# Graph network kernel: the last sums by target over two steps, a third tile buffer, smaller packets, and puts in another order

**Trace summary.** The page is one execution under the profiler, slowest core; times in us unless marked ns, Lnnn a source line. Parts: engine busy times, 40 slices in busy tenths (PEclk is TensorE's granted clock), DMA queues, the critical chain, the costliest instruction groups (busy, mean ns, idle before and its releaser), DMA issues.

```text
span 15027.4 us, 89264 instructions
## 1 busy us (share of the span) xinstructions
PE 5663.0 (38%) x33607; PEld 2601.8 (17%) x33607; DVE 4613.1 (31%) x6087; ACT 2849.3 (19%) x2186; POOL 6297.2 (42%) x6251
## 2 busy tenths in 40 slices
PE   0000000065656622222276577541014413505765
PEld 0000000055532200000022122111014311102222
DVE  4556400044410100000000199202138800036970
ACT  0111000000000000000000199201026600056960
POOL 5555677655520177777600000217677066201000
PEclk5555555555568855555588699775557656657987
DMA  5444320077789811111188855672235324834558
GB/s 186 163 165 164 53 41 21 26 288 287 283 330 409 331 36 43 44 44 44 47 346 358 319 192 184 226 301 90 62 103 204 152 73 175 328 137 141 183 189 377
DMA packets 747820, 2685.47 MB, mean 179 GB/s; under 512 B 195960, under 2 KB 405995, under 8 KB 664792
## 3 DMA queue, kind: packets, MB, share of 16 engines
q1 hardware_dynamic: 517666, 2380.87, 41.3%
q0 software_dynamic: 213744, 171.80, 4.7%
q10 hardware_dynamic: 16070, 128.24, 2.1%
HBM read 1913.69 MB, written 766.75 MB: 178 GB/s over the span
## 4 chain that ended last, share of the span: by engine, by line
another core or an unknown queue 38%; DMA 14%; PE 12%; ACT 11%; issue 10%; DVE 9%; ACTq 4%; DVEq 2%; POOL 1%; SPq 0%; POOLq 0%
DMA arena<-cells_w 8%; PE ps L626 5%; ACT arena L763 4%; ACTq L762 4%; ACT arena L761 3%; DMA arena<-cells_c 2%; PE ps L941 2%; DVE arena L558 2%; DMA arena<-cells_t 2%; ACT arena L1823 1%; PE ps L920 1%; DVE arena L830 1%; PE ps L914 1%; DMA arena<-a_edges 1%
## 5 line engine op out<-in xcount | busy, mean ns | idle before, releaser
L626 PE MATMUL ps<-arena 128*32 128x400 f32 (+2 forms) x12200 | 2608.9, 717 | 3021.7 <-issue 1579.4
L626 PEld LDWEIGHTS ps<-arena 128*32 128x32 f32 (+1 forms) x12200 | 708.6, 153 | 4916.4 <-issue 3210.1
L789 PE MATMUL ps<-arena 128*33 128x400 f32 x6400 | 1213.7, 526 | 572.3 <-DVE arena L780 571.0
L437 POOL DMA_INDIRECT cells_c<-arena x832 | 869.1, 1045 | 1147.2 <-DVEq L202 875.0
L644 DVE COPY carry<-ps 64x128 f32<-64x128 f32 (+1 forms) x5 | 1.5, 296 | 4052.0 <-PE ps L626 4052.0
L437 POOL DMA_INDIRECT sorted<-arena x832 | 806.6, 969 | 596.4 <-issue 308.6
L434 POOL DMA_INDIRECT arena<-t_kv,idx x832 | 803.3, 965 | 567.1 <-DMA idx<-in_src 317.5
L437 POOL DMA_INDIRECT cells_t<-arena x832 | 892.3, 1073 | 272.6 <-issue 272.6
L437 POOL DMA_INDIRECT xd<-arena x832 | 887.3, 1066 | 257.5 <-issue 253.4
L437 POOL DMA_INDIRECT cells_w<-arena x832 | 858.9, 1032 | 281.7 <-issue 281.7
L434 POOL DMA_INDIRECT arena<-t_a,arena x832 | 811.3, 975 | 304.6 <-issue 304.6
(11 more groups left out here) (515 smaller groups left out, 8741.4 us busy)
## 6 DMA issues: line engine op xcount, KB each, us to landing
arena<-cells_w SPq DMA_DIRECT2D x250, 3200.0 KB, 17.4
arena<-cells_c SPq DMA_DIRECT2D x100, 3200.0 KB, 18.1
cells_w<-arena SPq DMA_DIRECT2D x50, 3200.0 KB
cells_c<-arena SPq DMA_DIRECT2D x50, 3200.0 KB
cells_t<-arena SPq DMA_DIRECT2D x50, 3200.0 KB
arena<-cells_c SPq DMA_DIRECT2D x100, 1600.0 KB, 6.6
arena<-cells_t SPq DMA_DIRECT2D x50, 3200.0 KB
arena<-cells_t SPq DMA_DIRECT2D x100, 1600.0 KB, 6.6
```

Source lines behind the costliest of these rows:

```text
L437: return pool.indirect_dma_start(table, bass.IndirectOffsetOnAxis(ap=index, axis=0), source, None)
L626: mm = pe.matmul(bank[base + k][g * f:(g + 1) * f, 0:m], rows_of, tile[:, g * width + at:g * width + at + m], start=first, stop=last, skip ...
L789: last = pe.matmul(bank[4 * kind + 2 * h + c][64 * g:64 * g + 33, 0:400], own[:, t, :], moving[:, at:at + 400], start=t == 0, stop=t == NT ...
```

**Timings so far.**

- time, median of 3 runs: 15018.03 us (14886.34 to 15205.72)
- profiled execution, its own time: 15029.16 us
- its span: 15027.4 us
- mean granted clock of TensorE, share of full speed: 0.631
- busy: TensorE, VectorE, ScalarE, GpSimd: 5663.0, 4613.1, 2849.3, 6297.2 us
- puts of tables c and t, beside layers 3 to 5: 5194 to 7475 us
- puts into XD, first and last start: 11177.1 and 12914.4 us
- loads of the sums by target, first and last issue: 13127.5 and 13476.1 us

**Reference program.**

```python
def gcn(h, W, b):
    h = h @ W
    return jax.ops.segment_sum(h[s] * coef, t, num_segments=n) + b
...
layers = [(W1, b1, g1w, g1b, g1a), (W2, b2, g2w, g2b, g2a), (W3, b3, g3w, g3b, g3a), (W4, b4, g4w, g4b, g4a), (W5, b5, g5w, g5b, g5a)]
...
h1 = jax.ops.segment_sum((h @ W_encK.T + b_encK)[src], dst, num_segments=n)
K = _mlp3(h1, K_w0, K_b0, K_w1, K_b1, K_w2, K_b2)
ue = (h @ W_p1.T + b_p1)[src] + (h @ W_p2.T + b_p2)[dst]
U = _mlp3(ue, U_w0, U_b0, U_w1, U_b1, U_w2, U_b2)
E_new = jax.ops.segment_sum(K[src] * U, dst, num_segments=n)
...
dHdx = jax.grad(get_H)(x)
```

**Change tried.** The tiles of graph layers 3 to 5 use three buffers; the sorted edges, now three floats each, and what is computed from them lie outside the third buffer, and are read only once layer 3's own features are made. Tiles of table w are asked for in packets of at most 6400 bytes, before 25600. In the puts into XD, the reload of a buffer is asked for after eight of the 16 puts of a chunk, and the fetch of the sums by source comes after chunk 22, before after chunk 16; the pacing of dh1's tiles follows. The sums by target run over two steps with two sets of buffers, VectorE turns half of each step's rows, and the rows are asked for on ScalarE's queue.

```diff
-        SORTED = dram("sorted", (EP + 2, 4))
+        SORTED = dram("sorted", (EP + 2, 3))
...
-        E4 = region(12800, 4 * (J + 2))
-        EQS, EQD, SUM_C = region(16136, J + 1), region(16970, J + 1), region(17804, J)
-        INTS = region(16136, J).bitcast(I32)
+        E3 = region(22400, 3 * (J + 2))
+        EQS, EQD, SUM_C = region(32932, J), region(35428, J), region(33764, J)
...
-        DM, DOUT = region(41188, 2048), [region(19200, 2048), region(32100, 2048)]
+        DM, DOUT = [region(41188, 2048), region(34148, 2048)], [region(19200, 2048), region(32100, 2048)]
+        DMASK = [ps[:, b * 1024:b * 1024 + 32 * CJ] for b in range(2)]
...
-        DENSE = [("gcn1", 3, NT + 1), ("gcn2", 3, NT + 1), ("gcn3", 2, NT + 1), ("gcn4", 2, NT + 1), ("gcn5", 2, NT + 1),
+        DENSE = [("gcn1", 3, NT + 1), ("gcn2", 3, NT + 1), ("gcn3", 3, NT + 1), ("gcn4", 3, NT + 1), ("gcn5", 3, NT + 1),
...
-                sp.dma_start(TILE[b], source, max_dma_last_dim=4 * NR).then_inc(S[f"tile{b}"], 16)
+                sp.dma_start(TILE[b], source, max_dma_last_dim=NR if table == "w" else 4 * NR).then_inc(S[f"tile{b}"], 16)
...
             act.wait_ge(S["sorted"], 16 * J)
-            e4 = E4.rearrange("p (j k) -> p j k", k=4)
+            act.wait_ge(S["fm_made"], STEP["nm3"] + 7)
+            e4 = E3.rearrange("p (j k) -> p j k", k=3)
...
-            begin(dve, carry[:, 0:64], MASK)
-            with dve.Fori(0, IT) as it:
-                for b in range(2):
-                    await_prepared(dve, "dsum", it, b)
-                    dve.sem_inc(S[f"free{b}"], 1)
-                    scan(dve, MASK, DM, 64, carry).then_inc(S["scanned"], 1)
-                    dve.drain()
+            begin(dve, carry[:, 0:64], *DMASK)
+
+            def half_turned(k):
+
+                dve.wait_ge(S[f"loaded{k % 2}"], LOADED["dsum"] + LOADS["dsum"] * (k // 2 + 1))
+                if k >= 2:
+                    dve.wait_ge(S["dsum_out"], k - 1)
+                dve.tensor_copy(by_feature(DM[k % 2], 32), rows(DX[k % 2], 64).rearrange("p j f -> p f j")[:, 0:32, :])
+
+            half_turned(0)
+            for k in range(2 * IT):
+                b = k % 2
+                dve.wait_ge(S["prepared"], PREPARED["dsum"] + k + 1)
+                dve.drain()
+                dve.sem_inc(S[f"free{b}"], 1)
+                scan(dve, DMASK[b], DM[b], 64, carry, goes_on=firsts[b][:]).then_inc(S["scanned"], 1)
+                if k + 1 < 2 * IT:
+                    half_turned(k + 1)
+                dve.drain()
...
-            with act.Fori(0, IT) as it:
-                for b in range(2):
-                    prepare_act(act, "dsum", OD, it, b, (DM, 64), MASK, 32, DX[b])
-                    act.wait_ge(S[f"stored{b}"], it * 16 + STORED["dsum"])
-                    finish_act(act, "dsum", it, b, 64, R[64], DM, DOUT[b])
+
+            def rows_act(k):
+                b = k % 2
+                act.wait_ge(S[f"free{b}"], FREE["dsum"] + k // 2 + 1)
+                act.dma_start(rows(DX[b], 64), by_edge(XD)[:, step(k), :]).then_inc(S[f"loaded{b}"], 16)
+
+            def before_scan_act(k):
+                b = k % 2
+                act.wait_ge(S["scanned"], SCANNED["dsum"] + max(1, k))
+                act.copy(by_feature(DMASK[b], 32)[:, :, 1:CJ],
+                         OD.same[:, k * CJ + 1:(k + 1) * CJ].unsqueeze(1).broadcast_to([P, 32, CJ - 1]))
+                act.copy(firsts[b][:], OD.same[:, k * CJ:k * CJ + 1])
+                act.wait_ge(S[f"loaded{b}"], LOADED["dsum"] + LOADS["dsum"] * (k // 2 + 1))
+                act.copy(by_feature(DM[b], 32, 32), rows(DX[b], 64).rearrange("p j f -> p f j")[:, 32:64, :]).then_inc(S["prepared"], 1)
+
+            def after_scan_act(k):
+                b = k % 2
+                act.wait_ge(S["scanned"], SCANNED["dsum"] + k + 2)
+                act.wait_ge(S[f"stored{b}"], STORED["dsum"] + 16 * (k // 2))
+                act.copy(rows(DOUT[b], 64), turned(DM[b], 64)).then_inc(S["dsum_out"], 1)
+                act.drain()
+                act.dma_start(by_edge(R[64])[:, step(k), :], rows(DOUT[b], 64)).then_inc(S[f"stored{b}"], 16)
+
+            for b in range(STAGES):
+                act.wait_ge(S[f"given{b}"], 256 * len(range(b, 52, STAGES)))
+            rows_act(0)
+            rows_act(1)
+            before_scan_act(0)
+            before_scan_act(1)
+            for k in range(2 * IT):
+                if k + 2 < 2 * IT:
+                    rows_act(k + 2)
+                after_scan_act(k)
+                if k + 2 < 2 * IT:
+                    before_scan_act(k + 2)
...
             for c in range(52):
-                if c + 2 < 52:
-                    load(c + 2)
                 pool.wait_ge(S[f"to_give{c % STAGES}"], 16 * (c // STAGES + 1))
                 for j in range(16):
+                    if j == 8 and c + 2 < 52:
+                        load(c + 2)
                     put(pool, XD, at_d[:, 16 * c + j:16 * c + j + 1],
                         GS[c % STAGES][:, j * 64:(j + 1) * 64]).then_inc(S[f"given{c % STAGES}"], 16)
-                if c == 16:
+                if c == 22:
                     ends_pool(pool, "umlp", OS, P, HD)
...
-                c = 20 + t * 30 // NT
+                c = 26 + t * 24 // NT
                 sp.wait_ge(S[f"given{c % STAGES}"], 256 * (c // STAGES + 1))
 
             tiles_sp(sp, "dh1", "t", amid_puts)
-            for b in range(STAGES):
-                sp.wait_ge(S[f"given{b}"], 256 * len(range(b, 52, STAGES)))
-            for step in range(2 * IT):
-                it, b = step // 2, step % 2
-                sp.wait_ge(S[f"free{b}"], FREE["dsum"] + it + 1)
-                at = slice(step * CJ, step * CJ + CJ)
-                sp.dma_start(rows(DX[b], 64), by_edge(XD)[:, at, :]).then_inc(S[f"loaded{b}"], 16)
```

More of the change, by code:

```diff
@@ L239, in build @@
         starts = region(18700, NT)
-        SDWE = region(39836, 4 * J)
+        SDE = region(40668, 3 * J)
         pos_q = region(43164, J + GROUP).bitcast(I32)
@@ L957, in sort_pool @@
                     pool.wait_ge(S["places_made"], c // GROUP + 3)
-                put(pool, SORTED, pos_q[:, GROUP + c:GROUP + c + 1], SDWE[:, 4 * c:4 * c + 4]).then_inc(S["sorted"], 16)
+                put(pool, SORTED, pos_q[:, GROUP + c:GROUP + c + 1], SDE[:, 3 * c:3 * c + 3]).then_inc(S["sorted"], 16)
         def network():
@@ L1069, in cells_dve @@
             dve.wait_ge(S["sorted_read"], 16 * 5)
+            apart = sums[:, 8:10]
             dve.memset(ONES_J, 1.0)
@@ L1072, in cells_dve @@
             dve.tensor_scalar(INT2, E_I2, PITCH - 1, None, ALU.bitwise_and)
-            e4 = E4.rearrange("p (j k) -> p j k", k=4)
[L1074 to L1077, removed]
+            e4 = E3.rearrange("p (j k) -> p j k", k=3)
+            here, before = slice(1, J + 1), slice(0, J)
+            dve.tensor_tensor(EQS, e4[:, here, 0], e4[:, before, 0], ALU.is_equal)
+            dve.tensor_tensor(EQD, e4[:, here, 1], e4[:, before, 1], ALU.is_equal)
+            dve.tensor_tensor(apart, e4[:, J, 0:2], e4[:, J + 1, 0:2], ALU.not_equal)
             dve.tensor_copy(edge_keys[:, 0:1], e4[:, 1, 0:1])
@@ L1082, in cells_dve @@
             dve.drain()
-            dve.tensor_copy(OS.same[:], EQS[:, 0:J])
+            dve.tensor_copy(OS.same[:], EQS)
             dve.tensor_tensor(EQD, EQD, EQS, ALU.mult)
@@ L1086, in cells_dve @@
             dve.drain()
-            dve.tensor_tensor_scan(SUM_C, EQD[:, 0:J], ONES_J, 0.0, ALU.mult, ALU.add)
-            dve.tensor_tensor_scan(LEAD, EQD[:, 0:J], LAST_J, 1.0, ALU.mult, ALU.add)
-            dve.tensor_scalar(INTS, E_I2, 13, None, ALU.arith_shift_right)
+            dve.tensor_tensor_scan(SUM_C, EQD, ONES_J, 0.0, ALU.mult, ALU.add)
+            dve.tensor_tensor_scan(LEAD, EQD, LAST_J, 1.0, ALU.mult, ALU.add)
+            dve.tensor_scalar(cell_d, E_I2, 13, None, ALU.arith_shift_right)
             dve.drain()
@@ L1093, in cells_dve @@
             ready(dve, "run_ends")
-            dve.tensor_scalar(LAST_J, EQD[:, 1:J + 1], -1.0, 1.0, ALU.mult, ALU.add)
-            dve.tensor_scalar(DUMP_S, INTS, float(DUMP), None, ALU.add)
+            dve.tensor_scalar(LAST_J[:, 0:J - 1], EQD[:, 1:J], -1.0, 1.0, ALU.mult, ALU.add)
+            dve.tensor_tensor(LAST_J[:, J - 1:J], apart[:, 0:1], apart[:, 1:2], ALU.max)
+            dve.tensor_scalar(DUMP_S, cell_d, float(DUMP), None, ALU.add)
             dve.drain()
@@ L1113, in cells_dve @@
             ready(dve, "carries_made")
-            dve.tensor_tensor(INTS, PICK, DUMP_S, ALU.add)
+            dve.tensor_tensor(cell_d, PICK, DUMP_S, ALU.add)
             dve.tensor_tensor(INT2, PICK2, DUMP_D, ALU.add)
             dve.drain()
-            dve.tensor_scalar(cell_d, INTS, 13, None, ALU.logical_shift_left)
+            dve.tensor_scalar(cell_d, cell_d, 13, None, ALU.logical_shift_left)
             dve.drain()
@@ L1129, in cells_dve @@
             dve.drain()
-            dve.tensor_tensor(INTS, PICK, DUMP_S, ALU.add)
```

(14 more changed lines are left out.)

**Effect.** The kernel now needs 1.6% less time.

The kernel takes 14727.74 us (median of 10 runs, 14673.97 to 14892.10); the kernel before, run beside it, 15022.28 us (median of 10, 14886.34 to 15205.72). The ratio is 0.9842, with a 95% interval of 0.9793 to 0.9891: faster by 1.6%, where 3% was forecast. Ratios are taken over the runs of a kernel within 1.5% of its fastest, medians over all its runs. A second comparison of the two, told with the experiments, does not separate them by time alone; the stages of the traces do.

What follows compares the result with a forecast made beforehand. The prediction saw two stretches: layer tiles held by two buffers, and sums by target queued behind the dense product. 15018 - 150 - 300 = 14568 us, with some 10 us for sorted edges; predicted 14565 us, range 14400 to 14740.

Steps and rivals of the forecast that it cites:

- the third buffer: Graph layers 3 to 5 behind the edge puts: rate rises from 328 to layer 1's 428 GB/s, 150 us off.
- a third buffer brings nothing beside the puts: Graph layers while puts run: TensorE does only 286 matmuls in 800 us, DMA 12% busy, so no gain.
- packets counted as nothing: Tiles of the graph layers: smaller packets count as nothing, either way.
- The rival that they lose a quarter of the rate: All five layers: 6400-byte packets eat about 430 us of the gain, leaving 15000 us; no separate chance given.
- the sums themselves: Sums by target: ScalarE's 8 us sets the two-step form, about 215 us beside dh1, before 378 us.
- the puts and dh1's end: Puts into XD end near 12700 us instead of 12914; shared DMA may end dh1 near 13200 us.
- The idle time of 372 us: GpSimd waiting for the edge network's end after 17 chunks: six more chunks move in, about 23 us each.
- its start does not move: Dense product dh1, ahead of the crossing of partitions: it starts at the same time as before.
- the 130 us of reload waits: GpSimd's waits for its own puts before reloads, 130 us: they mostly go, helping the puts end earlier.
- the forecast's sum of 150 us for the layers and 300 us for the sums by target: Whole kernel: 150 us off the graph layers, sums by target ending about 300 us earlier, from 15018 to 14568 us.

Runs made afterwards that it cites:

- A second comparison of the two: The kernels after and before, both unchanged, run again in a second set: 14824.24 us for the kernel after, 14917.18 us for the kernel before.
- three variants of the kernel after: Against the kernel after: reload again ahead of the puts, 14285.04 us; puts held until the chain is done, 14409.75 us; sums' rows asked for behind dh1, 14503.76 us.

**Why the forecast was only half right.**

**The main cause of the measured outcome.** The gain comes from the sums by target, which now run over two steps and no longer stand behind the dense product dh1: from dh1's last matmul to the attention's backward products it takes 157 us instead of 535 us. With their rows asked for behind dh1 again it took 344 us, so the shorter form gives 191 us and the place beside dh1 187 us, of which dh1 hands back 82 us. The third tile buffer adds some 143 us. The kernel is faster by only 1.6% because GpSimd, with its reloads moved into the puts, no longer stops to wait for them, and its unbroken transfers starve TensorE in the chain of backward products ahead of dh1: 400 transposes take 662 us instead of 323 us, the chain 696 us instead of 492 us. With the reload alone put back ahead of the puts they took 177 us; with no put beside them, 25.7 us. The new put order as a whole does not pay: with the old one in the kernel after, the stretch from the first transpose to the attention's backward products took 1303 us in its one trace instead of 1357 us. What the early end of the puts gives dh1 (504 us instead of 683) and the stretch behind it (157 us instead of 266) is lost in the chain (696 us instead of 354).

**Right: the third buffer.** The forecast counted 150 us off for it, by the rate of layer 1; with the packets put back to 25600 bytes the graph layers took 4157 us, 143 us less than before. That a third buffer brings nothing beside the puts held too: 286 matmuls in 800 us, before and after.

**A term mis-sized: packets counted as nothing.** Packets of 6400 bytes lowered layer 1 from 430 to 418 GB/s and cost about 50 us over five layers, so the graph layers gained 94 us. The rival that they lose a quarter of the rate did not come.

**Half right: the sums themselves.** The forecast was 215 us in 8 us steps, beside dh1. Such steps came only behind dh1, without its traffic: there the two-step form took 204 us, 7.8 us a step. Beside dh1, with the DMA engines full at 427 GB/s, a step waited 13 us for its rows, and the sums took 455 us, 17.5 us a step. That did little harm, because the last scan still ended 28 us ahead of dh1 (13201 and 13229 us); the price is the 82 us by which dh1 ran longer.

**Near in the number, in part by luck: the puts and dh1's end.** The puts were to end near 12700 us, and the last started at 12679; but they also started 72 us earlier, and took 1573 us instead of 1737, 164 us less where 214 were counted. The product dh1 was to end near 13200 us and ended at 13229, from a start 136 us later than forecast and by a run of 504 us instead of the 611 us that the forecast implies. The idle time of 372 us, into which six more chunks of puts were to move ahead of the fetch of the sums by source, was a feature of that trace: in three variants of the kernel after, whose edge network ended at 11215 to 11553 us instead of 12027 us, GpSimd had none, and the chain began 189 to 471 us behind the crossing instead of 70 us.

**The step that failed: "its start does not move", said of dh1.** The edge network ended 68 us earlier, and yet dh1's first matmul came at 12725 us instead of 12589. The forecast had the fact in hand, 286 matmuls in 800 us beside puts, and used it for the third buffer only; it took the 130 us of reload waits as pure loss of GpSimd. They were what let TensorE run: with the reload put back, 80 transposes ran in 4.59 us at the end of one wait of 9.47 us, once the puts had landed. Without such waits the transposes did not end before the puts did: the last put started at 12679 us, the last 121 transposes ran in one go 6 us behind it, and dh1 began 47 us after it. The trace of the kernel before shows the effect of a pause at the first wait in the chain (timeline):

```profile
12124.36 0.26 PE L693 MATMUL ps<-ident,arena 64*64 64x64 f32 x1 [1.84 <-issue]
...
12125.09 0.57 POOL L2119 DMA_DIRECT2D arena<-d_edges  x1 [8.44 <-DMA xd<-arena]
...
12125.76 1.26 PE L693 MATMUL ps<-ident,arena 64*64 64x64 f32 x12 [1.14 <-issue]
```

Up to the end of GpSimd's wait of 8.44 us, one transpose in 2 to 2.8 us; behind it, twelve in 1.26 us. The reload moved into the puts, alone in the kernel before, made the chain 828 us long and the stretch from the first transpose to the attention's backward products 1781 us instead of 1579 us.

So the forecast's sum of 150 us for the layers and 300 us for the sums by target became, from the two traces, 94 (the graph layers) and 222 (378 and 48 gained, 204 given back), less 28 us in the remaining stages: 288 us. A second pair of traces gives 86 and 135 us for the two, and its edge network, which took 131 us more in the kernel after, left 90 us of that in the span; the size of the gain in time is therefore known only roughly.

The Trainium skill, "SBUF — State Buffer", section "Who interferes with whom", says that only the port pair shared by VectorE and GpSimd makes engines wait for each other, and gives TensorE read ports of its own. By that rule TensorE would not notice the puts. The measurement decides: 662 us beside unbroken puts against 25.7 us without, with VectorE busy 1.12 us of 100. By which path TensorE is starved stays open.

**What to carry to other kernels.**

A wait of one engine can be what lets another run: before taking a wait away, look in the trace at who gets going at its end. Where TensorE and long rows of indirect transfers share a stretch, reckon with as little as one instruction of TensorE per transfer, let the transfers run empty now and then, or keep them away from a chain that sets the end; 400 transposes cost 25.7 us with no put beside them, 177 us beside puts with pauses and 662 us beside puts without. Sums that wait behind a long load on one queue can be worth asking for on another: it gave 187 us here, less 82 us by which the load itself slowed down. Work moved into idle time that one trace shows is safe only if the idle time is there in other traces too.

**What the runs showed of the hardware that was not expected.**

TensorE's crawl beside unbroken puts isn't even: in each of the five traces that have it, the 200th transpose was followed by a stop of 84.5 us, through which some 60 puts went on; with pauses between the puts the stop took 18 to 24 us, with no puts 1.5 us. The profile names nothing that TensorE waited for there.

Beside GpSimd's indirect transfers in the edge network there are two states, and a kernel can stay in either. In the same 260 us of the edge network, with GpSimd fetching rows throughout, the kernel before and the one with the sums' rows behind dh1 (windows: busy time and count of TensorE's matmuls, its weight loads, VectorE, ScalarE and GpSimd, then granted clock, DMA share, GB/s):

```profile
10240.00:10500.00 260.00, 25.21 (x100) 20.84 (x100) 34.13 (x33) 25.04 (x20) 196.67 (x206) 0.51 0.24 73
```

```profile
10240.00:10500.00 260.00, 113.79 (x600) 96.80 (x600) 207.29 (x206) 148.27 (x119) 208.50 (x181) 0.67 0.52 189
```

The first does 100 matmuls at a granted clock of 0.51, the second 600 at 0.67, and its GpSimd loses little (181 transfers instead of 206). A step of the edge network takes some 265 us in the first state and 40 to 50 us in the second. Its scans took from 1165 to 1968 us over the traces, by no edit of the edge network, and where it crawled it stopped when GpSimd next paused: near 11100 us, between its fetches and its puts, in most traces, and near 11550 us with the reload moved into the puts of the kernel before. Two sets of runs put the kernel before at 14439 us (median of 7) and at 15057 us (median of 13); a difference of 600 us is of the size that the edge network shows, though the kernel before has no trace of the first set. What decides between the states was not found.
